# Scoring three tiles at once and moving additions from TensorE to GpSimd in a pipelined transformer block

**Profile.** The page is one execution under the profiler, slowest core; times in us unless marked ns, Lnnn a source line. Parts: engine busy times, 40 slices in busy tenths (PEclk is TensorE's granted clock), DMA queues, the critical chain, the costliest instruction groups (busy, mean ns, idle before and its releaser), DMA issues. The chain is left out here.

```text
span 2427.9 us, 64166 instructions
## 1 busy us (share of the span) xinstructions
PE 2006.6 (83%) x13675; PEld 1643.6 (68%) x13675; DVE 2119.8 (87%) x10733; ACT 1566.7 (65%) x5484; POOL 958.3 (39%) x1731
## 2 busy tenths in 40 slices
PE   2576888888888889888888888898888888888888
PEld 2454676677767667766766777676677677667677
DVE  1699999998999999999999999998999989999930
ACT  1355776766767676676767666676766767676652
POOL 2132444433444443444444334344434434443441
PEclk9679889988998888898899888888988989898765
DMA  7643233444323434432244443224444313430000
GB/s 113 75 51 44 34 47 57 57 52 53 46 38 43 58 57 51 55 50 37 40 58 57 53 52 50 39 37 58 57 50 55 48 30 49 57 57 9 8 4 7
DMA packets 153187, 114.96 MB, mean 47 GB/s; under 512 B 13690, under 2 KB 148456, under 8 KB 152776
## 3 DMA queue, kind: packets, MB, share of 16 engines
q1 hardware_dynamic: 152776, 110.50, 34.1%
HBM read 90.98 MB, written 6.49 MB: 40 GB/s over the span
## 5 line engine op out<-in xcount | busy, mean ns | idle before, releaser
L645 DVE MATCH_REPLACE8 left<-top,left 128x198 f32<-128x198 f32 x2400 | 815.4, 346 | 2.8 <-issue 2.8
L582 POOL TENSOR_TENSOR prob<-left,ex 128x198 f32<-128x198 f32 x800 | 477.1, 609 | 773.1 <-DVE left L645 600.2
L632 DVE MAX8 top<-left 128x8 f32<-128x198 f32 x2400 | 739.9, 349 | 4.6 <-issue 2.8
L1264 PE MATMUL pT<-ident,prob 128*99 128x128 f32 x1600 | 375.6, 321 | 81.9 <-POOL prob L582 73.8
L963 ACT ACTIVATE nmax<-top 128x1 f32<-128x1 f32 x800 | 150.3, 200 | 435.4 <-DVE top L632 417.2
L970 ACT ACTIVATE ex<-pS,nmax 128x198 f32<-128x198 f32 x800 | 296.6, 423 | 177.9 <-DVE left L645 166.4
L632 DVE MAX8 top<-pS 128x8 f32<-128x198 f32 x800 | 251.8, 353 | 158.4 <-issue 122.5
L1264 PEld LDWEIGHTS pT<-ident,prob 128*99 128x99 f32 x1600 | 247.2, 189 | 201.2 <-issue 83.5
L1076 PE MATMUL pA<-tokWT,X 126*99 126x128 f32 (+1 forms) x1280 | 298.1, 370 | 33.9 <-ACT xn2T L941 30.2
L573 POOL TENSOR_SCALAR hotS<-tok_iota,slotv 96x198 f32<-96x198 f32 x256 | 264.6, 1034 | 117.4 <-issue 85.2
L1076 PEld LDWEIGHTS pA<-tokWT,X 126*99 126x99 f32 (+1 forms) x1280 | 271.3, 282 | 47.6 <-issue 44.8
(11 more groups left out here) (160 smaller groups left out, 3356.0 us busy)
## 6 DMA issues: line engine op xcount, KB each, us to landing
X<-in_x_dram SPq DMA_DIRECT2D x192, 150.1 KB
X<-in_x_dram SPq DMA_DIRECT2D x192, 149.3 KB
X<-in_x_dram SPq DMA_DIRECT2D x192, 148.5 KB
QM<-QT SPq DMA_DIRECT2D x256, 24.8 KB, 1.9
HR<-Hs SPq DMA_DIRECT2D x32, 198.0 KB
out_dram<-Y SPq DMA_DIRECT2D x32, 198.0 KB
PT<-in_L_tok_W_dram SPq DMA_DIRECT2D x1, 294.0 KB, 2.8
PT<-in_L_ffn_b_dram SPq DMA_DIRECT2D x6, 8.0 KB
```

The costliest lines, as they stand in the source:

```text
L582: pool.tensor_tensor(prob[:, q.buf, :], left[:, q.buf, :], ex[:, q.buf, :], ALU.mult) \
L632: dve.max(top[:, q.buf, 8 * r:8 * r + 8], src).then_inc(top_found[r], 1)
L645: dve.match_replace(left[:, q.buf, :], what, src, TAKEN).then_inc(taken[r], 1)
L1264: ins = pe.transpose(pT[m.bank][0:LC, at:at + 128], prob[:, m.buf, LC * c:LC * c + LC], ident[:, :])
```

**Starting point.**

- median of 3 runs: 2421.53 us (2415.62 to 2426.02)
- profiled execution: 2429.64 us, span 2427.9 us
- VectorE (DVE) busy: 2119.8 us, 87% of the span
- TensorE matmul (PE) busy: 2006.6 us, 83%
- ScalarE (ACT) busy: 1566.7 us, 65%
- GpSimd (POOL) busy: 958.3 us, 39%
- granted TensorE clock, mean: 0.852 of full speed

**Reference program.**

```python
out = jnp.concatenate([cls, tokens], axis=1) + pos            # embedding, 14x14 patches
h = jnp.concatenate([cls_tok, out], axis=1)                   # 198 tokens of 128 features
attn = jnp.einsum('bhle,bhse->bhls', Q, K) / scale            # 8 heads
topv, top_idx = jax.lax.top_k(attn, 26)
sm = jax.nn.softmax(topv, axis=-1)                            # the other weights are zero
h = h + attention(layernorm(h))
gating, index = jax.lax.top_k(affinity, 24)                   # expert layer
out = out.at[idx].add(gating * x_e)                           # combine
h = h + out                                                   # the combine's residual
```

**Change tried.**

- TensorE scores tiles 0, 1 and 2 together in slot 0. For tiles 1 and 2 it waits until the exponentials of all tiles before tile 0 are made.
- The embedding products run in slots 2 to 8 instead of 0 to 7. The product that added the positions is left out; GpSimd adds the positions in SBUF in slot 9, and the statistics of the first layer norm and the copy for the residual wait for it.
- The product with the identity that added the residual in the combine is left out; GpSimd adds it to Y in slot 15, before the store.
- The reciprocals of the softmax sums are spread by PE transposes of the wide tile (for the tiles of 128 rows) where a product with the identity was.
- ScalarE's copy of the embedding goes to slot 8 (from 7), and that of H1 to slot 16 (from 15).

```diff
-    EMBED = (4, 4, 3, 3, 3, 3, 2, 2)
+    EMBED = (0, 0, 4, 4, 3, 3, 2, 2, 2)
...
-                    sp.wait_ge(h_copied, s.group(1) + 1)
+                    sp.wait_ge(h_added, s.group(1) + 1)
...
-                    sp.wait_ge(y_copied, g + 1)
+                    sp.wait_ge(y_added, g + 1)
...
+                    if t == 9 and s.runs(0):
+
+                        g = s.group(0)
+                        if s.known() and g == 0:
+                            pool.wait_ge(posb_ready, 1)
+                        pool.wait_ge(h_copied, g + 1)
+                        pool.tensor_tensor(Hs[:, :, :].rearrange("p (i c) d -> p i c d", i=G),
+                                           Hs[:, :, :].rearrange("p (i c) d -> p i c d", i=G),
+                                           posb[:, :, :].rearrange("p (a c) d -> p a c d", a=1)
+                                           .broadcast_to([LC, G, 2, D]), ALU.add).then_inc(h_added, 1)
+                    if t == 15 and s.runs(4):
+
+                        p, g = s.parity(4), s.group(4)
+                        pool.wait_ge(y_copied, g + 1)
+                        pool.wait_ge(h1_copied, g + 1)
+                        pool.tensor_tensor(Y[:, :, :], Y[:, :, :], H1[p][:, :, :], ALU.add).then_inc(y_added, 1)
...
-                    layer_stats(Hs, h_copied, stats, mv, stat_step, newton, s.group(0))
+                    layer_stats(Hs, h_added, stats, mv, stat_step, newton, s.group(0))
...
-                if t == 7 and s.runs(0):
+                if t == 8 and s.runs(0):
...
-                if t == 15 and s.runs(2):
+                if t == 16 and s.runs(2):
                     p, g = s.parity(2), s.group(2)
                     act.wait_ge(proj_done, g + 1)
-                    act.wait_ge(y_done, past(g - 1))
+                    act.wait_ge(y_added, past(g - 1))
...
-                    if q.valid and q.pair_starts:
-                        pe.wait_ge(exp_made, past(q.n - (1 if t == 1 else 2)))
+                    if q.valid and q.pair_starts and t != 1:
+                        pe.wait_ge(exp_made, past(q.n - 2))
...
                         if t:
                             score(s.tile(t + 1))
-
-
-                    if t < len(EMBED) and s.runs(0):
+                        else:
+                            pe.wait_ge(exp_made, past(q.n))
+                            score(s.tile(1))
+                            score(s.tile(2))
+
+
+                    if 2 <= t < len(EMBED) and s.runs(0):
                         g = s.group(0)
-                        if t == 0:
+                        if t == 2:
...
-                            if part < QS:
...
-                                ins = pe.matmul(dst, src, tokWT[0:kp, part, :], start=part == 0, stop=False)
-                            else:
-                                ins = pe.matmul(dst, ident[0:LC, 0:LC], posb[:, c, :], start=False, stop=True)
...
+                            ins = pe.matmul(dst, src, tokWT[0:kp, part, :], start=part == 0, stop=part == QS - 1)
...
-                            pe.matmul(pA[:, i * L:i * L + 128],
-                                      rwide[:, lo:lo + H, :].rearrange("p h e -> p (h e)"),
-                                      ident[:, :], start=True, stop=True)
+                            pe.transpose(pA[:, i * L:i * L + 128],
+                                         rwide[:, lo:lo + H, :].rearrange("p h e -> p (h e)"), ident[:, :])
...
-                        pe.matmul(dst, ident[0:LC, 0:LC], H1[s.parity(4)][:, r, :], start=True, stop=False)
                         for n in range(NSC):
                             ins = pe.matmul(dst, hotS[:, i, n, LC * c:LC * c + LC], XS[:, i, n, :],
-                                            start=False, stop=n == NSC - 1)
+                                            start=n == 0, stop=n == NSC - 1)
```

More of the change, by code:

```diff
@@ L210, in vit_block @@
         h_copied = sem("h_copied")
+        h_added = sem("h_added")
         stat_step = sem("stat_step")
@@ L283, in vit_block @@
         y_copied = sem("y_copied")
+        y_added = sem("y_added")
         N_W_LOADS = 18
@@ L1003, in _ @@
             pe.wait_ge(w_loaded, 16 * N_W_LOADS)
-            pe.wait_ge(posb_ready, 1)
             pe.wait_ge(bias_split, 7)
@@ L1068, in body @@
                         for n in range(sum(EMBED[:t]), sum(EMBED[:t + 1])):
-                            r, part = divmod(n, QS + 1)
+                            r, part = divmod(n, QS)
                             i, c = divmod(r, 2)
                             dst = pA[0:LC, r * D:r * D + D]
-                            if part < QS:
-                                kp = min(SH, P - SH * part) * CP
-                                lo = XPAD + P * (LC * c - 2) + SH * part
-                                src = X[0:kp, i, lo:lo + P * (LC - 1) + 1:P]
-                                ins = pe.matmul(dst, src, tokWT[0:kp, part, :], start=part == 0, stop=False)
-                            else:
-                                ins = pe.matmul(dst, ident[0:LC, 0:LC], posb[:, c, :], start=False, stop=True)
+                            kp = min(SH, P - SH * part) * CP
+                            lo = XPAD + P * (LC * c - 2) + SH * part
+                            src = X[0:kp, i, lo:lo + P * (LC - 1) + 1:P]
+                            ins = pe.matmul(dst, src, tokWT[0:kp, part, :], start=part == 0, stop=part == QS - 1)
                         if t == len(EMBED) - 1:
```

**Effect.** The edit saved 3.6% of the run time.

The changed kernel took 2335.28 us (2328.12 to 2340.71, 4 runs) against 2423.78 us (2415.62 to 2427.33, 4 runs) before, a ratio of 0.9638 with a 95% interval of 0.9598 to 0.9678, so 88.5 us less. The prediction was 2341 us, in 2318 to 2378.

The account below looks back on a forecast made before the run. The prediction took VectorE to set the pace, busy 1212.17 of 1300 us. From 2421.5 us it took 92 for waits, added 4 for fill and drain and 8 for new waits: 2341 us, range 2318 to 2378.

Parts of the forecast that it names:

- VectorE sets the pace, and its waits are the price: At group starts VectorE waits for scores of tiles 1 and 2; removing this gains about 2.9 us a group, 92 us.
- The scores of tiles 1 and 2: Scored right behind tile 0, they would be ready about 2 us before VectorE wants them.
- Work taken off TensorE lies off the path: TensorE loses two products in each of four row blocks, some 1.8 us a group, off the path.
- The transposes cost what the products did: On TensorE, the transposes were to cost the same as the products; no size in us given.
- GpSimd has room for two additions: GpSimd, idle over half the time, gains two 512-element additions of 1.3 us each; the residual's falls into a 3.98 us wait.
- The feared way to end slower: TensorE falls behind in slots 2 to 8, VectorE's statistics 3.5 us a group late: 2440 us; slower has chance 0.03.
- The wait at the turn of the device loop stays: VectorE's 2.92 us idle before tile 0 in every second group, although that score is ready, stays.
- The two small terms: 4 us for paying the two additions once in fill and drain; 8 us for waits appearing when VectorE is quicker.

**Why the prediction was right, and where it missed.**

**The main cause.** Before, VectorE, which paces the kernel, stood still for 1.6 to 4.2 us in every group of two images in the device loop: it had searched the group's first tile of 128 rows of attention scores, tile 0, and waited for the scores of tiles 1 and 2, which TensorE made only behind embedding products, expert products and transposes. Scoring three tiles in a row, with nothing else changed, took the kernel from 2421.5 to 2333.05 us, ratio 0.963 (0.9584 to 0.9675), as much as the whole change (0.9638, 0.9598 to 0.9678). In the profile the idle time before the searches that read score buffers fell from 158.4 to 66.1 us, by 92.3 us.

**VectorE sets the pace, and its waits are the price.** This step held. The forecast priced the wait before tiles 1 and 2 at 2.57 us and 3.2 us at the two kinds of group start, 2.9 us a group, 92 us in all. From the first to the last loop turn, 20 groups apart, the kernel before took 1975.68 - 558.87 = 1416.8 us and the changed one 1892.02 - 535.26 = 1356.8 us, which is 3.0 us a group. A group before took 70.8 us by this and not the 69.5 that the forecast divided by, which its sum does not use. The scores of tiles 1 and 2 were to be ready about 2 us before VectorE wants them; at one start after they were, by 2.2 us.

**Work taken off TensorE lies off the path.** This held. Its size came out as forecast by luck. The forecast counted 1.8 us a group for the products with the identity that went, taking each of the 256 records of a line as one product. There are only four row blocks a group, 128 products in 32 groups for each of the two lines, and each leaves two records: 57.2 + 56.9 us of busy time in these two groups of records, 3.6 us a group. That is not what TensorE gains, because neighbouring records overlap: before, the busy times of all groups of its matmul records add up to some 2455 us, where the engine was busy for 2006.6. With the additions on GpSimd and the transposes alone, tiles and embedding in their old slots, the kernel took 2419.26 us, ratio 0.9999 (0.9973 to 1.0024), while TensorE was busy 1089.41 instead of 1121.74 us between 600 and 1900 us, some 1.8 us a group. An engine that is 86% busy gave nothing when it was relieved, because what VectorE waited for was the place of two scores in TensorE's order.

**The transposes cost what the products did.** This step failed, at no cost. The products with the identity that spread the reciprocals of 128-row tiles left 128 records of 36.4 us, the transposes leave 64 of 20.1 us. The line of the products before and that of the transposes after (busy us, mean ns, idle before):

```profile
L1112 PE MATMUL pA<-ident,rwide 128*128 128x128 f32 x128 | 36.4, 376 | 4.4 <-ACT Hs L812 4.4
```

```profile
L1130 PE MATMUL pA<-ident,rwide 128*128 128x128 f32 x64 | 20.1, 314 | 4.0 <-ACT Hs L830 4.0
```

**GpSimd has room for two additions.** This held. Timeline of the changed kernel, copy, addition and statistics, then the residual's addition:

```profile
1101.67 0.60 ACT L830 ACTIVATE Hs<-pA 99x512 f32<-99x512 f32 x1
1102.35 1.27 POOL L545 TENSOR_TENSOR Hs<-Hs,posb 99x512 f32<-99x512 f32 x1 [3.67 <-ACT Hs L830]
1106.95 0.85 DVE L669 BATCH_NORM_STATS2 stats<-Hs 99x6 f32<-99x128 f32 x4
...
1119.47 1.28 POOL L554 TENSOR_TENSOR Y<-Y,H 99x512 f32<-99x512 f32 x1 [2.26 <-ACT Y L970]
1120.72 1.05 POOL L591 TENSOR_SCALAR hotS<-tok_iota,slotv 96x198 f32<-96x198 f32 x1
```

They took 1.27 and 1.28 us, where 1.3 had been scaled from 396 elements. VectorE came to the statistics 3.3 us after the addition had ended, and the second addition lies in time that GpSimd had idled away. The feared way to end slower, an embedding so late that VectorE waits for its statistics, did not come: between 600 and 1900 us VectorE's list of waits in the changed kernel has none before the statistics.

**The wait at the turn of the device loop stays.** This held. The timelines show a wait of about 2.6 to 3.0 us before tile 0 eleven times before and eleven times after, at every second group from 558.87 to 1975.68 us and from 535.26 to 1892.02 us; the loop has twelve turns of two steps, so eleven jumps back. The steps written out ahead of the loop and behind it have none, the first tile of all apart. VectorE at four of them, first before, then after:

```profile
558.87 0.37 DVE L632 MAX8 top<-pS 128x8 f32<-128x198 f32 x1 [2.62 <-issue]
...
1975.68 0.37 DVE L632 MAX8 top<-pS 128x8 f32<-128x198 f32 x1 [3.01 <-issue]
```

```profile
535.26 0.92 DVE L650 MAX8 top<-pS 128x8 f32<-128x198 f32 x3 [2.67 <-issue]
...
1892.02 0.91 DVE L650 MAX8 top<-pS 128x8 f32<-128x198 f32 x3 [2.74 <-issue]
```

The Trainium skill, page "Runtime: NRT & Kernel Launch", section "Instruction fetch mechanics", says that a taken branch whose target is not at hand makes the engine fetch it before it goes on. The place and the regularity of the eleven waits agree; no run here tried a loop of another length.

**The two small terms.** The forecast added 4 us for filling and draining and 8 us for waits that a quicker VectorE would meet. Neither is seen. From VectorE's first step after the weights are loaded to TensorE's first score of tile 0 it is 44.0 us before and 42.8 after, and from the last such score to the end 176.2 and 176.9 us. Here are TensorE's scores of tile 0 (first and last start us), before and after:

```profile
L1028 PE MATMUL pS<-KT,QMtail x128: 330/382/595, 79.7 to 2251.7; 128*64 128x198 f32 x128
```

```profile
L1045 PE MATMUL pS<-KT,QMtail x128: 331/382/595, 74.3 to 2152.8; 128*64 128x198 f32 x128
```

Without them the sum would have been 2421.5 - 92 = 2329.5 us, and with them it was 2341; both lie within 6 us of the measured 2335.28 us, whose runs spread from 2328.12 to 2340.71. The profiled spans overstate the gain: the profiled execution before took 2429.64 us, longer than any of the four timed runs, and of the 98.2 us between the two spans 4.2 are the weights, which VectorE had at 35.71 us in one execution and at 31.49 in the other; in those of the four experiments it had them between 30.47 and 33.60 us.

**What the forecast did not see.** Either half of the reordering is nearly enough. With the embedding moved to slots 2 to 8 and tiles 1 and 2 left in slot 1 the kernel took 2343.54 us, ratio 0.9655 (0.9603 to 0.9706). I had put that at 2365 us, since only 1.74 to 2.00 us of embedding go from ahead of the scores. At the eleven loop turns the wait before tiles 1 and 2 did shrink by about that much, from 2.8 to 1.2 us on average. At the ten group starts between them more went: the waits of 2.8 to 3.8 us, 3.3 on average, were gone. At the one looked at closely, the embedding had itself waited 1.32 us for a copy by ScalarE, and then the granted clock fell from 1.00 to 0.50 and the products up to the scores took about 1.3 us longer. Tile 2's score came 6.4 us after that of tile 0 before, and 2.0 us after it with the embedding moved. How much of the last 1.3 us is the clock alone was not tried by itself.

**What to carry to other kernels.**

Where one engine paces the kernel, look in its timeline for the instruction before which it stands still, and then in the other engine's program order for what stands between the result before and the one it waits for: moving two scores ahead of other work gave 3.7%, and taking some 1.8 us of busy time a group off an engine that was busy 86% of the time gave nothing. Work in front of an urgent result costs more than its own duration when it has waits of its own. Before a busy time is turned into a price for one product, count the products in the program: records can be more than products, and their times overlap. A wait that returns at every turn of a device loop is told from the others by its period; here, about 2.6 to 3.0 us before and after, its size did not change with the order inside the loop.

**What the runs showed of the hardware.**

- The granted clock in short stretches is one of two levels, 1.00 (2.4 GHz) and 0.50 (1.2 GHz). In one group start before, TensorE was busy for 0.88 of 2.20 us at 1.00, and the clock was 0.94 on average in the next 2.30 us and 0.50 in the 5.5 us after them although TensorE never stopped; with the embedding moved there was no such gap and the clock stayed at 1.00. The Trainium skill, page "TensorE: Matmul & The Clock Gate", section "Part 1: The HAM clock gate", describes these two levels and that recent activity decides between them; the trace agrees on the levels, and this fall came after a pause. No run here tried the pause by itself.
- The mean clock did not set the time. Between 600 and 1900 us it was 0.92 with the three tiles scored together alone and 0.88 with the whole change, at 2333.05 and 2335.28 us; with the additions alone it was 0.87 as before, and so was the time.
- A product of 128x128 f32 leaves two matmul records and a transpose of the same size one: 128 records and 36.4 us against 64 and 20.1 us for the same 64 results. Counts of records are not counts of products. Records of TensorE also overlap: with 114 us in two groups of records gone, and half of the 128 above, the engine's busy time fell by 39.8 us.
- An addition of 99x512 f32 on GpSimd took 1.27 us, of 128x396 1.02 us.
